# Other hand-over order in the last stage of a graph layer kernel on one Trainium2 core

## The chip, the cores and the metric

The program runs on one core of a Trainium2 chip. Its time is the device time of one execution in microseconds (us), launch to end. TensorE is written PE (its weight loads PEld), VectorE DVE, ScalarE ACT, GpSimd POOL, SyncE SP. The engines run their own instruction streams in order and meet only at semaphores.

## The reference

Two layers of a graph network over 3125 nodes of 256 features and 50000 edges. Each layer adds, to the node features x, an edge aggregation and an attention mix of the normalised rows, and then a mixture of 8 experts of the normalised rows. The change lies in the second layer, whose end the reference computes as follows (the aggregation sums `x[src]` per destination and divides by the degree):

```python
    out = jnp.concatenate([x, agg], axis=-1) @ weight          # _L1_gnn_ref
    out = out / jnp.linalg.norm(out, axis=-1, keepdims=True)
    return out + bias
...
    feat = jnp.mean(x, axis=0)                                  # _L1_ffn_ref, one batch: feat is x
    w = jax.nn.softmax(feat @ Wr + br, axis=-1)
    h = jnp.einsum('bfd,edh->bfeh', x, W1) + b1
    h = jax.nn.relu(_bn(h, g1, be1, m1, v1))
    h = jnp.einsum('bfeh,ehk->bfek', h, W2) + b2
    h = jax.nn.relu(_bn(h, g2, be2, m2, v2))
    y = jnp.einsum('bfeh,ehd->bfed', h, Wo) + bo
    return jnp.einsum('bfed,fe->bfd', y, w)
...
    x = x + _L1_gnn_ref(xn, ...) + _L1_mix_ref(xn[None], ...)[0]
    x = x + _L1_ffn_ref(_layernorm(x, axis=-1)[None], ...)[0]
```

`_bn(h, g, b, m, v)` is `g * (h - m) * rsqrt(v + 1e-3) + b`, for each expert and each of 256 channels. Every node passes through all 8 experts here.

## The kernel before

The 3125 rows are 25 tiles of 125 rows (`NT`, `TP`), in 5 groups of 5 (`NG`, `GT`). Seven stages follow one another; `stage_end(n)` makes all engines meet. Nothing is scheduled by a tool: each engine's program is written out by hand, and semaphore counts say how far the other engines must be. Matrix products keep float32 precision by three products of a high and a low half (`hi_lo_products`, its matmuls are all on line 529).

**Stage 6** holds the first layer's routed experts (32 units), then makes the second layer's normalised rows, stores them in a table in device memory, and gathers them back by edge (POOL, `x_rows`, line 980) for the aggregation; the attention mix runs beside it. On POOL the order there is: gathers of the first experts' results (`cg`, line 971), a wait until the table is stored, then the gathers of `x_rows`.

**Stage 7** is the stage of the change. It has two parts.

*The tile loop*, t = 0 to 24, with a step of its own on each engine. PE at step t: `out_product(t)` (10 matmuls: the aggregation's weights, into banks `pb[t % 2]` and `pa[t % 3]`), `turn_out(t - 4)` (two transposes of the normalised tile `hn` into `pt`), `gate_product(t - 6)` (six small matmuls into `pg` for the routing logits). ACT at step t: a copy of `pb` to `g1` (line 2011), `hn` of tile t - 4 (line 2017), the square sum of tile t - 1 (line 2024), the high half `xT` of tile t - 5 (line 2028). DVE at step t: `out_add(t)` (line 3140), `out_rows(t - 2)` (lines 3146 to 3150: adds the row into z and takes its mean and variance), `out_lower(t - 5)` (line 3156), and after every fifth tile `logits` (line 3162). POOL at step t: `out_root(t)` (line 1000, the root of the square sum), `row_root(t - 2)` (lines 1005 and 1006, the root of the variance). At some steps the loop also holds work for the experts: the batch norms' constants (`norms_first`, a power on POOL at line 1015, `norms_last`) and the split of the first expert's weights in a high and a low half (POOL, lines 1018 and 1020). `gate_product` of the first tile of a group waits until `logits` has read the group before out of `pg`.

*The expert layers*: 8 experts e, each in 10 units m (`UNITS`): group g, and u = 0 for its first three tiles or u = 1 for its last two. `unit_a` is the first product of a unit, `unit_b` the second, `unit_d` the third. PE's order at m is `unit_a(m + 1)`, `unit_d(m - 1)` without its last tile, `unit_b(m)`, `unit_d(m - 1)`'s last tile. After a and b, ACT applies norm and relu into `gf` (line 2037) and copies the high half to `act9` (line 2040), DVE makes the low half (line 3204). `unit_d`'s result is added into z by DVE with the routing weight (line 2776). The sum of the experts' biases, one product of the routing weights with `bo`, is made in layer e = 0, between the units: `turn_weights` (line 1686) and three `bias_product` (line 1692) for each group, all through the one bank `pg`, each waiting for DVE to have added the one before (`add_bias`, line 3230). While a layer runs, POOL splits the weights of a later one (`split_expert`, lines 937 and 939).

The wait at the end of `unit_b`, and what it counts:

```python
            pe.wait_ge(s["up_ps"], F_B(m) + 2)
            pe.nop().then_inc(s["act_used"], 2)
```

`up_ps` counts finished groups of a and b on PE itself, so PE waits here for the results of its own `unit_b`; `act_used` tells ACT that buffers of `act9` are free.

Of the kernel before, what the change touches and what calls it, by code (L numbers as in the profile page):

```python
# [25 lines left out]
P = 128  # L26
# [121 lines left out]
def build(nc, ctx, a, out):  # L148
# [44 lines left out]
    hn = sb("hn", [TP, GT, D])  # L193
    hT = [sb(f"hT{k}", [P, H, GT, TS], R32) for k in range(2)]
# [209 lines left out]
    s8 = ExitStack()  # L404
    ohs1 = sb("ohs1", [P, WS], F32, s8)
    iow1 = sb("iow1", [P, WS], F32, s8)
    s8.close()
# [201 lines left out]
    def _(sp):  # L609
# [126 lines left out]
        for e in range(NE):  # L736
# [2542 lines left out]
```

## Time and profile before

| what | value |
| --- | --- |
| runs | 3131.37 us median of 3 (3128.07 to 3131.99) |
| profiled execution | 3128.32 us, its span 3126.6 us (1.7 us lie around the span) |
| busy share of the span | PE 84%, PEld 76%, DVE 56%, ACT 44%, POOL 36% |
| mean granted TensorE clock | 0.872 of 2.4 GHz |
| tile loop, first product to first unit | 2483.3 to 2596.1 us |
| expert layers, first unit to last store | 2596.1 to 3126.6 us |

All times in rows are microseconds from the span's start. The span is what the profiler saw of one execution; differences worked out in it are taken off the median of the runs. The granted clock is the share of 2.4 GHz that TensorE was given in a stretch; it has two levels, 1.2 and 2.4 GHz, so 0.8 means a mixture.

### The profile page before, as it was taken

The page shows a single profiled execution, that of the slowest core. Times are in us where ns is not written, and L with a number is a line of the kernel's source. Part 1 is how long each engine was busy: PE and PEld are TensorE (multiplying, and loading weights), DVE is VectorE, ACT ScalarE, POOL GpSimd, SP SyncE. Part 2 cuts the span into 40 slices and gives each one's busy share as a digit, 9 for nine tenths or more (in the row PEclk, how much of TensorE's full clock was granted, in tenths as well). Part 3 has the DMA queues.
Part 4 walks back from the last instruction along what each step waited for, and adds up shares of the span by engine and source line. Part 5 has one row for each costly group of instructions (what it writes and reads, how often), then busy time and mean ns, then how long its engine had stood idle before and what let it go on. Part 6 is the DMA issues. An engine that isn't in the chain of part 4 may idle for free.

```text
span 3126.6 us, 46981 instructions
## 1 busy us (share of the span) xinstructions
PE 2616.0 (84%) x16167; PEld 2388.8 (76%) x16167; DVE 1747.2 (56%) x4272; ACT 1382.5 (44%) x3168; POOL 1113.5 (36%) x1235
## 2 busy tenths in 40 slices
PE   6778997999799879698669991778798877899998
PEld 5668996899699879655568880777788756788888
DVE  4666785777677766677861216443333353455554
ACT  3325654565455545499312222110111234477666
POOL 1313541544245336500002216777677541000100
PEclk9879998999799999899759995666666788899999
DMA  4211111112111202322134445333333400000001
GB/s 103 77 28 28 47 42 56 39 42 58 43 39 43 63 23 59 89 77 72 49 114 135 141 123 158 101 99 103 90 103 103 83 17 11 11 11 11 11 1 42
DMA packets 151115, 198.90 MB, mean 64 GB/s; under 512 B 55309, under 2 KB 112381, under 8 KB 150754
## 3 DMA queue, kind: packets, MB, share of 16 engines
q0 software_dynamic: 37088, 94.23, 11.6%
q1 hardware_dynamic: 113794, 101.67, 11.3%
q8 instruction: 133, 2.18, 0.3%
q14 instruction: 100, 0.82, 0.1%
HBM read 162.21 MB, written 33.62 MB: 63 GB/s over the span
## 4 chain that ended last, share of the span: by engine, by line
PE 33%; POOL 7%; issue 5%; DVE 3%; ACT 2%; DMA 2%; DVEq 0%; POOLq 0%; SPq 0%; ACTq 0%; PEldq 0%
PE pb L529 11%; POOL x_rows L980 6%; PE pa L529 4%; PE pb L1474 4%; PE pa L1485 3%; PE pt L529 2%; PE pg L1528 2%; PE pt L1528 2%; POOL cg L971 1%; PE pg L1485 1%; PE pa L1622 1%; DMA x_rows<-table,srcT 1%; ACT gf L2037 1%; PE pa L1407 1%; PE pg L529 1%
## 5 line engine op out<-in xcount | busy, mean ns | idle before, releaser
L857 POOL DMA_INDIRECT gat<-table,srcT x400 | 408.9, 1022 | 358.2 <-DVE m L2451 258.9
L980 POOL DMA_INDIRECT x_rows<-table,srcT x392 | 388.7, 992 | 140.1 <-issue 110.6
L529 PE MATMUL pa<-w,act 128*125 128x256 f32 x2400 | 357.9, 287 | 10.2 <-DVE act L2210 10.1
L529 PE MATMUL pb<-hT,w 128*128 128x378 f32 (+1 forms) x1920 | 347.7, 319 | 3.7 <-DVE hT L2286 3.7
L529 PEld LDWEIGHTS pa<-w,act 128*125 128x125 f32 x2400 | 314.8, 187 | 14.6 <-DVE act L2210 14.6
L3204 DVE TENSOR_TENSOR act<-gf,act 128x378 fp32r<-128x378 f32 (+1 forms) x320 | 174.3, 545 | 252.5 <-ACT act L2040 252.1
L529 PEld LDWEIGHTS pb<-hT,w 128*128 128x128 f32 x1920 | 297.7, 195 | 6.7 <-DVE hT L2286 5.3
L2037 ACT ACTIVATE gf<-pb,bne 128x378 f32<-128x378 f32 (+1 forms) x320 | 194.5, 608 | 183.2 <-PE pb L529 167.7
L2210 DVE TENSOR_TENSOR act<-gf,act 128x378 fp32r<-128x378 f32 (+1 forms) x360 | 173.4, 484 | 172.5 <-ACT act L1767 170.6
L1764 ACT ACTIVATE gf<-pb,b1s 128x378 f32<-128x378 f32 (+1 forms) x320 | 165.9, 518 | 112.0 <-PE pb L529 102.4
L1946 ACT ACTIVATE ohx<-ohx,ex 128x48 f32<-128x48 f32 x800 | 183.2, 320 | 6.7 <-DVE ohx L2648 6.7
L1767 ACT ACTIVATE act<-gf 128x378 fp32r<-128x378 f32 (+1 forms) x360 | 168.4, 468 | 11.4
L529 PE MATMUL pb<-xT,fw 128*128 128x378 f32 (+1 forms) x960 | 158.7, 314 | 4.1 <-ACT gf L2037 4.0
L1528 PE MATMUL pg<-oh,x_rows 128*128 128x48 f32 x784 | 139.9, 336 | 26.1 <-DMA x_rows<-table,srcT 22.3
L529 PE MATMUL pb<-act,fw 128*128 128x378 f32 (+1 forms) x960 | 159.9, 317 | 0.0
L1528 PEld LDWEIGHTS pg<-oh,x_rows 128*128 128x128 f32 x784 | 133.2, 255 | 34.0 <-DMA x_rows<-table,srcT 26.8
L2040 ACT ACTIVATE act<-gf 128x378 fp32r<-128x378 f32 (+1 forms) x320 | 149.6, 467 | 10.1
L529 PEld LDWEIGHTS pb<-xT,fw 128*128 128x128 f32 x960 | 144.6, 193 | 10.9 <-ACT gf L2037 6.2
L529 PEld LDWEIGHTS pb<-act,fw 128*128 128x128 f32 x960 | 147.5, 196 | 3.8 <-issue 3.8
L937 POOL CAST fw<-fraw 128x1536 fp32r<-128x1536 f32 x7 | 10.3, 1468 | 389.4 <-DVE z L2776 389.4
L962 POOL DMA_INDIRECT xtok<-table,tabi x64 | 60.7, 948 | 236.8 <-PE pt L1463 145.9
L1974 ACT ACTIVATE hid<-pb,b1u 128x256 f32<-128x256 f32 x128 | 60.6, 474 | 172.0 <-PE pb L1474 172.0
(470 smaller groups left out, 5574.6 us busy)
## 6 DMA issues: line engine op xcount, KB each, us to landing
e<-in_L_ffn_W_dram SPq DMA_DIRECT2D x40, 512.0 KB, 4.5
spill<-m SPq DMA_DIRECT2D x80, 170.0 KB, 1.9
msg<-spill SPq DMA_DIRECT2D x40, 340.0 KB, 2.9
yslots<-yo SPq DMA_DIRECT2D x64, 128.0 KB, 2.0
w1r<-in_L_mix_W_dram SPq DMA_DIRECT2D x7, 1024.0 KB, 4.9
gat<-table,srcT POOLq DMA_INDIRECT x400
x_rows<-table,srcT POOLq DMA_INDIRECT x392, 2.7
table<-hn SPq DMA_DIRECT2D x10, 560.0 KB
```

The source lines that it names most:

```text
L529: mm = nc.tensor.matmul(ps, lhs(l), rhs(r), start=first and n == 0, stop=last and n == 2)
L857: pool.indirect_dma_start(out=gat[:, i % 2, c, :], out_offset=None, in_=table0, in_offset=bass.IndirectOffsetOnAxis(ap=srcT[:, i * GC + c: ...
L980: pool.indirect_dma_start(out=x_rows[:, n % UB, c, :], out_offset=None, in_=table1, in_offset=bass.IndirectOffsetOnAxis(ap=srcT[:, n * UC ...
L1474: last = nc.tensor.matmul(pb[:, f % 2, 0:UT], e1[:, u % 3, k, f * P:(f + 1) * P], xtT[:, u % 2, k, :], start=k == 0, stop=k == H - 1)
L1528: last = nc.tensor.matmul(win_bank(n)[:, h * W:(h + 1) * W], x_rows[:, b, c, h * P:(h + 1) * P], oh1[:, b, c, :], start=c == 0, stop=c == ...
L1764: nc.scalar.activation(gf[:, f % 2, 0:n], pb[:, f % 2, 0:n], func, bias=bias, scale=scale).then_inc(s["gf_done"], 1)
L1767: nc.scalar.activation(act_[0][:, f % 4, 0:n], gf[:, f % 2, 0:n], ACT.Copy).then_inc(s["f_hi"], 1)
L1946: last = nc.scalar.mul(ohx[:, b, c, h, :], ohx[:, b, c, MH, :], ex[:, n * CG + c, h:h + 1])
L2037: nc.scalar.activation(gf[:, f % 2, 0:n], pb[:, f % 2, 0:n], ACT.Relu, bias=bias, scale=scale).then_inc(s["gf_done"], 1)
L2040: nc.scalar.activation(act9[0][:, slot, 0:n], gf[:, f % 2, 0:n], ACT.Copy).then_inc(s["f_hi"], 1)
L2210: nc.vector.tensor_tensor(act_[1][:, f % 4, 0:n], gf[:, f % 2, 0:n], act_[0][:, f % 4, 0:n], ALU.subtract).then_inc(s["f_lo"], 1)
L3204: nc.vector.tensor_tensor(act9[1][:, slot + f, 0:n], gf[:, f, 0:n], act9[0][:, slot + f, 0:n], ALU.subtract).then_inc(s["f_lo"], 1)
```

## The change

In the tile loop the steps of ACT, DVE and POOL are reordered. ACT's step t becomes `hn(t - 4)`, `xT(t - 5)`, square sum of t - 1, copy of t. DVE's becomes `logits`, `out_lower(t - 5)`, `out_add(t)`, `out_rows(t - 2)`. POOL's becomes `row_root(t - 2)`, `out_root(t)`. POOL's split of the first expert's weights is cut into six pieces of 256 columns, in steps 12 to 17. The batch norms' constants leave the loop for stage 6: SP loads ten contiguous rows blocks (`bnraw`) there in place of ten element-wise loads in stage 7, PE transposes them after the first experts' last unit, DVE copies them out, POOL takes the power between the `cg` gathers and the wait for the table, DVE finishes them in the first group of window sums. In the expert layers the wait at the end of `unit_b` goes, with its count (`unit_d` now counts 4 instead of 2, and ACT's waits follow), and the 20 bias items move from layer 0 to layers 1 and 2, one to each unit (m = 10 to 29).

```diff
@@ names of units @@
+    bias_items = {UNITS + 4 * g + k: (g, k) for g in range(NG) for k in range(4)}
@@ SP, stage 6 and stage 7 @@
+        for n in range(2):
+            for k, name in enumerate(("g", "be", "m", "v", "b")):
+                p9(bnraw[(n * 5 + k) * NE:(n * 5 + k + 1) * NE, :], a[f"L1_ffn_{name}{n + 1}"])
         sp.wait_ge(s["tab_go"], past["tab_go"] + 1)
...
-        for n in range(2):
-            for k, name in enumerate(("g", "be", "m", "v", "b")):
-                p9(bnp[:, n, k, :], a[f"L1_ffn_{name}{n + 1}"].rearrange("e (h p) -> p (e h)", p=P), True)
@@ POOL, stage 6 @@
+        pool.wait_ge(s["bn_go"], 1)
+        nc.gpsimd.tensor_tensor(bnp[:, :, 3, :], bnp[:, :, 3, :], bnh[:, :, :], ALU.pow).then_inc(s["bn_go"], 1)
         pool.wait_ge(s["t1_st"], 32 * NG + 16)
@@ POOL, tile loop @@
         for t in range(NT + 2):
+            if t >= 2:
+                row_root(t - 2)
             if t < NT:
                 out_root(t)
-            if t >= 2:
-                row_root(t - 2)
-            if t == 10:
-                pool.wait_ge(s["bn_go"], 1)
-                nc.gpsimd.tensor_tensor(bnp[:, :, 3, :], bnp[:, :, 3, :], bnh[:, :, :], ALU.pow).then_inc(s["bn_go"], 1)
-            if t == 14:
+            k = t - 12
+            if 0 <= k < 3 * H:
                 pool.wait_ge(s["f_ld0"], 32 + 48)
-                me.link(pool, nc.gpsimd.tensor_copy(fw[0][:, 0], fraw[:, 0]))
-            if t == 18:
-                me.link(pool, nc.gpsimd.tensor_tensor(fw[1][:, 0], fraw[:, 0], fw[0][:, 0], ALU.subtract))
+                me.link(pool, nc.gpsimd.tensor_copy(fw[0][:, 0, k], fraw[:, 0, k]))
+                me.link(pool, nc.gpsimd.tensor_tensor(fw[1][:, 0, k], fraw[:, 0, k], fw[0][:, 0, k], ALU.subtract))
@@ PE, expert layers @@
-            pe.wait_ge(s["up_ps"], F_B(m) + 2)
-            pe.nop().then_inc(s["act_used"], 2)
...
-                    mm.then_inc(s["act_used"], 2)
+                    mm.then_inc(s["act_used"], 4)
...
-            if e == 0 and u == 0:
-                turn_weights(g)
             if m:
                 unit_d(m - 1, first_tiles(m - 1))
-            if e == 0 and u == 1:
-                bias_product(g, 1)
+            if m in bias_items:
+                q, k = bias_items[m]
+                if k == 0:
+                    turn_weights(q)
+                else:
+                    bias_product(q, k - 1)
             unit_b(m)
             if m:
                 unit_d(m - 1, last_tile(m - 1))
-            if e == 0:
-                bias_product(g, 2 * u)
@@ ACT, tile loop (hn and xT stand first, the square sum and the copy last) @@
-            if t < NT:
-                act.wait_ge(s["y_ps"], Y_AGG + t + 1)
-                nc.scalar.activation(g1[:, t % G_RING, :], pb[0:TP, t % 2, 0:D], ACT.Copy).then_inc(s["act9"], 1)
             if 4 <= t < NT + 4:
...
+            if t < NT:
+                act.wait_ge(s["y_ps"], Y_AGG + t + 1)
+                nc.scalar.activation(g1[:, t % G_RING, :], pb[0:TP, t % 2, 0:D], ACT.Copy).then_inc(s["act9"], 1)
@@ DVE, stage 6 @@
+        dve.wait_ge(s["pe_go"], 12 + RR)
+        me.link(dve, nc.vector.tensor_copy(bnp[:, :, :, :].rearrange("p n k (e h) -> p (n k) e h", h=H),
...
@@ DVE, tile loop @@
         for t in range(NT + 6):
+            if t > 6 and (t - 6) % GT == 0:
+                logits((t - 6) // GT - 1)
+            if 5 <= t < NT + 5:
+                out_lower(t - 5)
             if t < NT:
                 out_add(t)
             if 2 <= t < NT + 2:
                 out_rows(t - 2)
-            if 5 <= t < NT + 5:
-                out_lower(t - 5)
-            if t > 6 and (t - 6) % GT == 0:
-                logits((t - 6) // GT - 1)
-            if t == 9:
-                norms_first()
-            if t == 13:
-                norms_last()
@@ DVE, expert layers (after lower_b(m)) @@
+            if m in bias_items:
+                q, k = bias_items[m]
+                if k == 0:
+                    keep_weights(q)
+                else:
...
+                    add_bias(q, k - 1)
```

ACT's rows in the middle of the tile loop, before the change: a step begins with the copy to `g`.

```order
L2011 ACTIVATE g<-pb 125x256
L2017 ACTIVATE hn<-z,w_nr,w_rs 125x256
L2024 ACTIVATE g_sq,ss<-g 125x256
L2028 ACTIVATE xT<-pt 128x2x125
L2011 ACTIVATE g<-pb 125x256
```

And with the change:

```order
L2021 ACTIVATE hn<-z,w_nr,w_rs 125x256
L2026 ACTIVATE xT<-pt 128x2x125
L2033 ACTIVATE g_sq,ss<-g 125x256
L2036 ACTIVATE g<-pb 125x256
L2021 ACTIVATE hn<-z,w_nr,w_rs 125x256
```

The copy, which waits for PE's `out_product(t)`, moved from the front of the step to its end, so `hn` of tile t - 4 no longer stands behind it.

PE's rows at the start of the expert layers, before the change, from `unit_a(0)` on: products of the bias (`pg`) stand between all three products of a unit.

```order
L529 MATMUL pb<-xT,fw 128x378 x12
L529 MATMUL pb<-xT,fw 128x252 x12
L1686 MATMUL pg<-ident,lg 40x125
L529 MATMUL pb<-act,fw 128x378 x12
L1692 MATMUL pg<-be,cwT 125x512
L529 MATMUL pb<-xT,fw 128x378 x12
L529 MATMUL pa<-fw,act 125x256 x12
L1692 MATMUL pg<-be,cwT 125x512
L529 MATMUL pb<-act,fw 128x252 x12
L529 MATMUL pa<-fw,act 125x256 x6
L1692 MATMUL pg<-be,cwT 125x256
```

With the change the same place on PE has none of them:

```order
L532 MATMUL pb<-xT,fw 128x378 x12
L532 MATMUL pb<-xT,fw 128x252 x12
L532 MATMUL pb<-act,fw 128x378 x12
L532 MATMUL pb<-xT,fw 128x378 x12
L532 MATMUL pa<-fw,act 125x256 x12
L532 MATMUL pb<-act,fw 128x252 x12
L532 MATMUL pa<-fw,act 125x256 x6
```

The bias rows went to layers 1 and 2; there PE's rows of units 10 to 12 read, with the change:

```order
L1693 MATMUL pg<-ident,lg 40x125
L532 MATMUL pb<-act,fw 128x378 x12
L532 MATMUL pt<-fw,act 125x256 x6
L532 MATMUL pb<-xT,fw 128x378 x12
L532 MATMUL pa<-fw,act 125x256 x12
L1699 MATMUL pg<-be,cwT 125x512
L532 MATMUL pb<-act,fw 128x252 x12
L532 MATMUL pa<-fw,act 125x256 x6
L532 MATMUL pb<-xT,fw 128x252 x12
L532 MATMUL pt<-fw,act 125x256 x6
L1699 MATMUL pg<-be,cwT 125x512
```

One bias row stands in each unit, with a whole unit of products between it and the next, where in layer 0 up to three stood in two units.

## Rows read from the trace of the kernel before

**Rows 1.** Stages: length, busy PE, PEld, DVE, ACT, POOL, granted clock, DMA share, GB/s.

```profile
2499.40:2582.40 83.00, 61.01 (x324) 49.58 (x324) 40.72 (x137) 27.80 (x90) 32.66 (x57) 0.82 0.08 20
2582.40:2596.10 13.70, 10.14 (x53) 9.61 (x53) 6.85 (x23) 5.93 (x17) 8.76 (x12) 0.62 0.03 7
2596.10:2707.50 111.40, 86.52 (x438) 70.69 (x439) 41.41 (x90) 46.65 (x89) 0.00 (x0) 0.88 0.02 7
2707.50:3113.10 405.60, 380.64 (x2673) 362.71 (x2671) 219.09 (x447) 283.05 (x556) 30.83 (x12) 1.00 0.05 14
```

**Rows 2.** Timeline, one step of the tile loop: start, length, instruction, idle time before.

```profile
2506.67 0.39 ACT L2011 ACTIVATE g<-pb 125x256 f32<-125x256 f32 x1 [2.09 <-PE pa L1622]
2506.95 0.59 ACT L2017 ACTIVATE hn<-z,w_nr,w_rs 125x256 f32<-125x256 f32 x1
...
2507.59 0.43 PE L1633 MATMUL pt<-ident,hn 125*128 125x125 f32 x2 [0.96 <-ACT hn L2017]
...
2508.44 0.95 PE L529 MATMUL pb<-awo,xT 128*125 128x256 f32 x6
...
2508.53 0.54 POOL L1005 TENSOR_TENSOR w_rs<-w_ve,w_half 125x1 f32<-125x1 f32 x1
...
2508.86 0.15 DVE L3150 TENSOR_SCALAR w_ve<-w_mv 125x1 f32<-125x1 f32 x1
...
2509.15 0.19 POOL L1006 TENSOR_TENSOR w_nr<-w_nm,w_rs 125x1 f32<-125x1 f32 x1
...
2510.29 0.38 ACT L2011 ACTIVATE g<-pb 125x256 f32<-125x256 f32 x1 [2.08 <-PE pa L1622]
```

**Rows 3.** Timeline of PE, two out_products with nothing between them.

```profile
2489.52 1.05 PE L529 MATMUL pb<-awo,xT 128*125 128x256 f32 x6
...
2491.09 1.06 PE L529 MATMUL pb<-awo,xT 128*125 128x256 f32 x6
```

**Rows 4.** Timeline of PE, a gate_product that opens a group.

```profile
2520.49 0.79 PE L529 MATMUL pg<-gw,xT 128*125 128x8 f32 x6 [1.57 <-DVE lg L3162]
```

**Rows 5.** Timeline of PE, expert layers, unit_a of the first two units.

```profile
2596.12 5.68 PE L529 MATMUL pb<-xT,fw 128*128 128x378 f32 x24
```

**Rows 6.** Timeline of PE, expert layers, two units (one group) and the next start.

```profile
2902.54 2.25 PE L529 MATMUL pb<-xT,fw 128*128 128x378 f32 x12
...
2906.04 1.57 PE L529 MATMUL pb<-act,fw 128*128 128x252 f32 x12
...
2907.91 0.95 PE L529 MATMUL pa<-fw,act 128*125 128x256 f32 x6 [0.30 <-PE pb L529]
...
2908.70 1.58 PE L529 MATMUL pb<-xT,fw 128*128 128x252 f32 x12
...
2910.12 0.88 PE L529 MATMUL pt<-fw,act 128*125 128x256 f32 x6
...
2910.83 2.26 PE L529 MATMUL pb<-act,fw 128*128 128x378 f32 x12
...
2913.39 0.94 PE L529 MATMUL pt<-fw,act 128*125 128x256 f32 x6 [0.30 <-PE pb L529]
...
2914.16 2.23 PE L529 MATMUL pb<-xT,fw 128*128 128x378 f32 x12
```

**Rows 7.** Groups by line, the bias sum: busy, mean ns, idle before, releasers.

```profile
L1692 PE MATMUL pg<-be,cwT 40*125 40x512 f32 (+1 forms) x30 | 14.6, 568 | 11.5 <-DVE z L3230 11.3
...
L1686 PE MATMUL pg<-ident,lg 125*40 125x125 f32 x5 | 1.5, 308 | 10.6 <-DVE z L3230 8.1 <-DVEq L3236 2.5
```

**Rows 8.** Timeline: POOL beside DVE (two layers' rows), and POOL's power and gathers.

```profile
2892.70 3.66 POOL L939 TENSOR_TENSOR fw<-fraw,fw 128x1536 fp32r<-128x1536 f32 x1
...
2893.38 3.40 DVE L3204 TENSOR_TENSOR act<-gf,act 128x378 fp32r<-128x378 f32 x1 [0.35 <-ACT act L2040]
...
2520.19 5.44 POOL L1015 TENSOR_TENSOR bnp<-bnp,bnh 128x32 f32<-128x32 f32 x1
...
1955.94 0.95 POOL L980 DMA_INDIRECT x_rows<-table,srcT  x1 [11.61 <-DMA table<-hn]
```

More of the change, by code:

```diff
@@ L193, in build @@
     hn = sb("hn", [TP, GT, D])
+    s0 = ExitStack()
+    bnraw = sb("bnraw", [2 * 5 * NE, D], F32, s0)
+    bnp = sb("bnp", [P, 2, 5, NE * H], F32, s0)
+    bns = sb("bns", [P, NE, 4, H], F32, s0)
+    bnh = sb("bnh", [P, 2, NE * H], F32, s0)
+    ohs1 = sb("ohs1", [P, WS], F32, s0)
+    iow1 = sb("iow1", [P, WS], F32, s0)
+    s0.close()
     hT = [sb(f"hT{k}", [P, H, GT, TS], R32) for k in range(2)]
@@ L403, in build @@
     s7.close()
[L404 to L407, printed above, removed]
     s78.close()
@@ L1505, in _ @@
             expert_down(u, f)
+        pe.wait_ge(s["p9_ld"], 32 + 16 * 10)
+        for h in range(H):
+            last = nc.tensor.transpose(pb[:, 0, h * P:h * P + 2 * 5 * NE], bnraw[:, h * P:(h + 1) * P], ident[0:2 * 5 * NE, 0:2 * 5 * NE])
+        last.then_inc(s["pe_go"], 1)
         for g in range(NG):
@@ L2018, in _ @@
                                      ).then_inc(s["hn_ready"], 1)
+            if t >= 5:
+                n = t - 5
+                act.wait_ge(s["t_ps"], GT + T_FFN1 + n + 1)
+                nc.scalar.activation(xT[0][:, n // GT, :, n % GT * TS:n % GT * TS + TP],
+                                     pt[:, n % 2, 0:H * P].rearrange("p (h c) -> p h c", h=H)[:, :, 0:TP], ACT.Copy).then_inc(s["t_hi"], 1)
             if 1 <= t < NT + 1:
@@ L2038, in hidden9 @@
             act.wait_ge(s["gf_done"], F + 3)
-            act.wait_ge(s["act_used"], free)
+            if free is not None:
+                act.wait_ge(s["act_used"], free)
             nc.scalar.activation(act9[0][:, slot, 0:n], gf[:, f % 2, 0:n], ACT.Copy).then_inc(s["f_hi"], 1)
@@ L2053, in act_a @@
             for f in range(2):
-                hidden9(F_A(m) + f, f, 2 * u + f, SUB[u][1] * TS, bne[:, e % 2, 1, f:f + 1], bne[:, e % 2, 0, f:f + 1],
-                        F_FFN1 + 4 + (2 if m == 2 else max(0, 4 * (m - 2))))
+                hidden9(F_A(m) + f, f, 2 * u + f, SUB[u][1] * TS, bne[:, e % 2, 1, f:f + 1], bne[:, e % 2, 0, f:f + 1], None)
         def act_b(m):
@@ L2060, in act_b @@
                 hidden9(F_B(m) + f, f, 4 + 2 * u + f, SUB[u][1] * TS, bne[:, e % 2, 3, f:f + 1], bne[:, e % 2, 2, f:f + 1],
-                        F_FFN1 + 4 * m + 2)
+                        F_FFN1 + 4 * m if m >= 2 else None)
         act_a(0)
@@ L3028, in _ @@
                 me(nc.vector.tensor_tensor(bsum[:, 2, :], bsum[:, 0, :], bsum[:, 1, :], ALU.add))
-                dve.wait_ge(s["p9_ld"], 32 + 32)
+                dve.wait_ge(s["p9_ld"], 32 + 16 * 12)
                 split([w[:, :, :] for w in gw], gwf[:, :, :])
+                dve.wait_ge(s["bn_go"], 2)
+                me(nc.vector.tensor_tensor(bnp[:, :, 0, :], bnp[:, :, 0, :], bnp[:, :, 3, :], ALU.mult))
+                me.link(dve, nc.vector.tensor_tensor(bnp[:, :, 4, :], bnp[:, :, 4, :], bnp[:, :, 2, :], ALU.subtract))
+                me.link(dve, nc.vector.tensor_tensor(bnp[:, :, 4, :], bnp[:, :, 4, :], bnp[:, :, 0, :], ALU.mult))
+                for n in range(2):
+                    by_e = [bnp[:, n, k, :].rearrange("p (e h) -> p e h", h=H) for k in (0, 1, 4)]
+                    me(nc.vector.tensor_copy(bns[:, :, 2 * n, :], by_e[0]))
+                    me(nc.vector.tensor_tensor(bns[:, :, 2 * n + 1, :], by_e[2], by_e[1], ALU.add))
+                me.join(dve)
+                dve.nop().then_inc(s["bn_go"], 1)
                 dve.wait_ge(s["pe7"], 1)
@@ L3218, in add_unit @@
                 if i == SUB[u][1] - 1:
-                    done = F_FFN1 + 4 * m + (10 if m + 1 < NE * UNITS else 8)
+                    done = F_FFN1 + 4 * m + 8
                 add_weighted(Y_EXP1 + e * NT + t0 + i, unit_banks[u][i], e, t0 + i, done)
@@ L3253, in _ @@
             lower_b(m)
-            if e == 0 and u == 1:
-                add_bias(g, 1)
+            if m in bias_items:
[3 more added lines that the diff above has]
+                else:
+                    before, left = SUB[(m - 1) % 2]
+                    dve.wait_ge(s["y_used"], Y_EXP1 + 3 + (m - 1) // 2 * GT + before + left - 1)
+                    add_bias(q, k - 1)
             if m:
```

40 lines of the change are left out of this document (7 added, 33 removed).

## Prediction

> **What bounds the kernel now.** I read the page first (the table above), then the stages by windows, then the timeline of one period in each stage, then the groups by line. The page's shares average seven stages; only the windows show where PE idles [rows 1]. From 2707.5 us on, layers 1 to 7 run with PE busy 380.64 of 405.60 us at the full granted clock: PE is the bound. The tile loop (here from tile 6's copy to tile 24's) has PE busy 61.01 of 83.00 us at a mean clock of 0.82, so there PE waits and is also slowed. Layer 0 takes 111.40 us for the products that a later layer makes in about half of that, at 0.88.
>
> *Tile loop.* One period is 3.62 us, from copy to copy (2506.67 to 2510.29) [rows 2]. It closes in a ring: `out_product` ends, ACT copies it, only then makes `hn` of an older tile (0.59, done at 2507.54), PE has stood idle 0.96 for that and turns it at 2507.59, makes the gate product and starts the next `out_product` at 2508.44. `hn` needs nothing of that copy; it only stands behind it on ACT. Besides, PE waits 1.57 for `logits` where a group opens [rows 4]; there are four such places (tiles 5, 10, 15 and 20).
>
> *Layers.* In a group of two units (2902.54 to 2914.16, 11.62 us) PE stops twice, after each `unit_b`, 0.30 on its own result [rows 6]. The stop costs more than the 0.30 shown: `unit_b` of 252 columns takes 1.87 to the next start (2906.04 to 2907.91), the same twelve matmuls without a stop 1.42 (2908.70 to 2910.12). In layer 0 the bias products idle PE 11.5 and 10.6 us, nearly all of it until DVE has emptied `pg` [rows 7].
>
> **The change, part by part.**
>
> 1. *Order in the tile loop.* With `hn` first, what is left of the ring is PE's own work. `turn_out` and `gate_product` take 0.85 (2507.59 to 2508.44) [rows 2]. An `out_product` followed at once by the next takes 1.57 (2489.52 to 2491.09) [rows 3]; that is the row for it, since turn and gate no longer wait for its result. Sum 2.42 a tile. Do the other engines allow it? DVE is busy 40.72 / 18 = 2.26 a tile, ACT 1.54, POOL 1.81 [rows 1]. All are below 2.42, DVE by little. The long dependence, now, is copy of tile t, variance of tile t - 2 (2508.86 + 0.15, so 2.34 after the copy's start), POOL's root (2508.53 to 2509.34, 0.81), `hn` (0.59) [rows 2]: 3.7 us, against two periods or 4.8 until PE wants that tile. So PE becomes the bound, if it has the full clock. 18 tiles x 2.42 = 43.6, against 83.0: **39.4 gained**. In this is that the `logits` wait goes: DVE now reads `pg` before the step's other work, which leaves 0.1 or 0.2 of the 1.57 at four places; I take 0.4 off for it: 39.0. POOL's six pieces (five us of work, as in the two whole ones) bring POOL to 2.4 a tile for six tiles; hidden by the margin of 1.1 in the dependence above; uncovered they cost at most 6 x 0.8 = 4.8.
>
>    I take the loop to hold the full clock: its mean of 0.82 [rows 1] is a mixture of both levels, the step of [rows 2] ran at the upper one, and the lower one set in behind waits such as that of [rows 4], which go.
>
> 2. *The drain of the loop.* After tile 24's copy, 13.70 us pass until the first unit [rows 1]. With the new order three tiles' variances (22, 23, 24) follow one another on DVE, about 1.8 each with the low half between them, then root 0.81, `hn` 0.59, two transposes, two halves and the gate product: 5.8 + 0.9 + 0.6 + 1.3 + about 1.0 = 9.6. **4.1 gained.**
>
> 3. *No own wait in a unit.* For one group: 1.87 - 1.42 = 0.45 at the 252-column unit; 2.56 - 2.08 = 0.48 at the 378-column one (2910.83 to 2913.39, against 3.50 - 1.42 for `unit_a` of 378 from 2902.54, whose 3.50 to 2906.04 holds two tiles of 0.71); the tile after each stop restarts in 0.79 and 0.77 instead of 0.71, 0.14 together [rows 6]. That is 1.07 of 11.62, so 10.55 a group. Layers 1 to 7 have 35 groups: 37.5. What could be late next is the low half for `unit_d`, since ACT and DVE get half a microsecond less for each unit; ACT's load rises to 283.05 / 371 = 0.76 of the time, DVE's to 0.65 with the bias adds, so no engine takes over by load. One place is known to be late: while POOL subtracts (3.66), a DVE subtraction beside it takes 3.40 instead of 0.55 [rows 8]. POOL has six such splits in layers 1 to 7 (12 instructions, 30.83 us, [rows 1]). PE already loses something there; at most it loses the half group's gain again, 0.53 each: 3.2. **34.3 gained.**
>
>    The Trainium skill (TensorE: Matmul & The Clock Gate, section on what happens when a matmul is issued) says that a matmul's drain overlaps the next matmul in a stream, and puts the drain near 175 ns. By that an estimate for 70 stops would be 12 us in place of 37.5. The rows here show 0.45 to 0.54 a stop, refill included; the sum goes by them.
>
> 4. *Bias sum out of layer 0.* Layer 0 then is five groups of 10.55 = 52.8, plus 2.2 for the first 24 matmuls at the lower clock (5.68 instead of 3.5, [rows 5, 6]), plus the 2.5 that PE waits for the softmax before the first weight turn, which I leave in [rows 7]: 57.5. In layers 1 and 2 the products cost their busy time, 14.6 + 1.5 = 16.1, with no wait if each has a whole unit (over 5 us) for DVE to empty `pg`. 111.4 - 57.5 - 16.1 = **37.8 gained**. This holds layer 0's own five groups of point 3, and its return to the full clock.
>
> 5. *Batch norms in stage 6.* In the loop they cost nothing that can be seen, since PE was waiting. In stage 6 they cost: ten loads on SP before a wait for the unit table, where SP has nothing else; two transposes and a copy after the last unit, while the `cg` gathers are awaited; seven small DVE operations, at most 1 us, beside gathers that bound that stretch; and POOL's power, 5.44, before the gathers of `x_rows`. POOL idles 11.61 there until the table is stored [rows 8], so the power fits. **0**; bounds 0 and 5.4 + 1.0.
>
>    The Trainium skill (SBUF — State Buffer, section on who interferes with whom) says that a DVE operation with two SBUF inputs and a GpSimd operation that reads SBUF take one port pair as an exclusive lock for the whole instruction. The pair of rows at 2892.7 agrees [rows 8]. By the rule the power could hold up the last adds of the `cg` rows, which are on the way to the table; that is the upper bound above.
>
> Sum: 39.0 + 4.1 + 34.3 + 37.8 = 115.2. The profiled span 3126.6 becomes 3011.4; the profiled execution's 3128.32 becomes 3013.1, and the median of the runs, 3131.37, becomes **3016**. About 0.2%, 6 us, is what a measurement of this kernel can tell from no change.
>
> **The rivals.**
>
> *The loop stays at the lower clock.* For it: 0.82 and 0.62 now [rows 1], and PE's work there is short matmuls. Against: the idle 0.96 and 1.57 go. At 1.2 GHz the period is at most twice 2.42: 43.6 more, 3059; for half of the tiles 3038. Chance 0.13.
>
> *The stop is paid elsewhere.* `unit_d` or the next `unit_a` waits for ACT or DVE in place of PE's own result. If only the shown 0.30 of each stop returns, layers 1 to 7 gain 21 instead of 37.5: 3032; if nothing does, with layer 0's five groups, 3016 + 34.3 + 5.4 = 3056. For it: the low halves are the last to come. Against: the loads above. Chance 0.14.
>
> *POOL blocks DVE in every tile.* `out_root(t)` now follows `row_root(t - 2)` and can fall on DVE's add into z, which reads two tiles of SBUF. DVE then has 2.26 + 0.54 = 2.8 (the 0.54 of a root in [rows 2]), and the period follows DVE: 18 x 0.4 = 7, with the pieces' 4.8 up to 3028. This is what the exclusive lock of the page on SBUF in the Trainium skill would do here. Against: whichever is late shifts the other, and the margin is 1.1. Chance 0.08.
>
> *Slower: the denser layers lower the granted clock.* Place: the expert layers, which then take 57.5 + 405.6 - 34.3 + 16.1 = 444.9 at full clock. To eat 115.2 they would need 560, so it decides at a mean clock of 0.79; at 0.75 the time would be 3164. For it: the clock did vary in this stage. Against: it read 1.00 over 405.6 us with PE busy 94% [rows 1], and it fell after waits, not after dense work. Chance 0.03.
>
> *Nothing to measure*, several of the gains failing together: 0.02.
>
> **How the numbers follow.** The forecast has 0.60 and its own range is 3004 to 3030: below by a drain and unit stops that pay a little more, above by the pieces, the power and the DVE operations uncovered (4.8 + 6.4). The range takes in the lower clock for most of the loop and the stop paid elsewhere: 3003 to 3055. Faster by over 0.2%: 0.95; within 0.2%: 0.02; slower: 0.03.
>
> **What would show it.** Step 1: copies of `pb` about 2.4 apart, PE's transposes without a wait for `hn`, a mean clock near 1. Step 2: under 10 us from the last copy to the first `unit_a`. Step 3: no wait of PE on its own product, groups of 10.55. Step 4: layer 0 near 57 us, bias products without idle time. Step 5: the first `x_rows` gather at the same time as before, within 1 us. I am wrong most of all if DVE, whose 2.26 a tile leaves little, sets the loop's pace, or if the clock does not rise.

## The result, and the profile after

The changed kernel takes **3020.78 us** (median of 8 runs, 3014.56 to 3025.88), the kernel before, run beside it, 3129.22 (8 runs): a ratio of 0.9652, 95% interval 0.9641 to 0.9662, so 108 us are gained. Forecast were 3016 and a gain of 115.

The profiled execution took 3026.61 (span 3024.9), 6 above the median. That lies ahead of the last stage: `cg`'s first gather starts at 1885.91 us against 1879.33 before, and over the twelve kernels run below, three of them with stage 6 as before, it starts anywhere from 1875.5 to 1886.4. The last stage itself, once its loop runs, repeats to 0.1 us. So I compare stretches: from tile 6's copy in the loop to the end of the span it was 627.13 us before (2499.42 to 3126.55) and is **519.68** now (2505.21 to 3024.89), 107.4 less.

The stages by windows answer to [rows 1]: the loop from tile 6's copy to tile 24's, the drain, layer 0, layers 1 to 7, with the same columns.

```profile
2505.21:2549.93 44.72, 44.50 (x324) 40.91 (x323) 38.39 (x130) 29.28 (x93) 29.28 (x67) 1.00 0.06 19
2549.93:2561.65 11.72, 9.35 (x52) 8.92 (x51) 6.61 (x23) 4.71 (x13) 8.63 (x12) 0.66 0.01 2
2561.65:2620.81 59.16, 57.76 (x404) 57.26 (x404) 31.42 (x71) 45.52 (x88) 0.11 (x1) 0.95 0.04 14
2620.81:3011.13 390.32, 381.68 (x2707) 368.42 (x2706) 231.34 (x466) 282.92 (x556) 31.00 (x12) 1.00 0.05 14
```

| stretch | before | after | gained | forecast |
| --- | --- | --- | --- | --- |
| loop, tile 6's copy to tile 24's | 83.0 | 44.7 | 38.3 | 39.0 |
| drain | 13.7 | 11.7 | 2.0 | 4.1 |
| layer 0 | 111.4 | 59.2 | 52.2 | 53.9 |
| layers 1 to 7, bias items in them | 405.6 | 390.3 | 15.3 | 18.2 |
| from there to the end | 13.4 | 13.8 | -0.3 | none |

(Forecast for layer 0 is 111.4 - 57.5, for the layers 34.3 - 16.1. The loop's first six tiles are left out: from PE's first product to tile 6's copy they take 13.9 us in this execution and 15.5 in some of the kernels that are the same there.) The loop has PE busy 44.50 of 44.72 us at the full clock: PE became its bound. One step of it, answering to [rows 2]:

```profile
2507.40 0.38 ACT L2036 ACTIVATE g<-pb 125x256 f32<-125x256 f32 x1 [0.20 <-PE pa L1630]
...
2507.99 0.95 PE L532 MATMUL pb<-awo,xT 128*125 128x256 f32 x6
...
2508.22 0.49 DVE L3167 SCALAR_TENSOR_TENSOR z<-g,ssr,z 125x256 f32<-125x256 f32 x1
...
2508.47 0.60 ACT L2021 ACTIVATE hn<-z,w_nr,w_rs 125x256 f32<-125x256 f32 x1 [0.68 <-POOL w_nr L1012]
...
2509.64 0.38 PE L1641 MATMUL pt<-ident,hn 125*128 125x125 f32 x2
...
2510.43 0.95 PE L532 MATMUL pb<-awo,xT 128*125 128x256 f32 x6
...
2510.60 0.54 POOL L1006 TENSOR_TENSOR ssr<-ss,w_half 125x1 f32<-125x1 f32 x1
2510.66 0.48 DVE L3167 SCALAR_TENSOR_TENSOR z<-g,ssr,z 125x256 f32<-125x256 f32 x1
```

`hn` is done at 2509.07, 0.57 before PE turns it, and PE shows no idle time; product follows product after 2.44. DVE's add into z takes 0.47 to 0.49 in all 18 tiles, also beside a root of POOL that has begun before it (the last two rows), so no root blocks it. In the drain PE waits again (same columns):

```profile
2551.40 0.43 PE L1641 MATMUL pt<-ident,hn 125*128 125x125 f32 x2 [0.74 <-ACT hn L2021]
2551.59 0.80 PE L532 MATMUL pg<-gw,xT 128*125 128x8 f32 x6
2553.85 0.68 PE L1641 MATMUL pt<-ident,hn 125*128 125x125 f32 x2 [1.46 <-ACT hn L2021]
2554.30 1.39 PE L532 MATMUL pg<-gw,xT 128*125 128x8 f32 x6
...
2557.87 3.92 PE L532 MATMUL pg<-gw,xT 128*125 128x8 f32 x18
2561.65 6.25 PE L532 MATMUL pb<-xT,fw 128*128 128x378 f32 x24
2569.31 2.33 PE L532 MATMUL pb<-act,fw 128*128 128x378 f32 x12 [1.40 <-ACT gf L2044]
```

Behind the wait of 1.46 the same six gate matmuls take 1.39 instead of 0.80: that is the level of 1.2 GHz, and it lasts into the first units. One group of layer 0 follows; its rows answer to [rows 6]:

```profile
2584.28 1.57 PE L532 MATMUL pa<-fw,act 128*125 128x256 f32 x12
2585.69 1.57 PE L532 MATMUL pb<-act,fw 128*128 128x252 f32 x12
2587.10 0.88 PE L532 MATMUL pa<-fw,act 128*125 128x256 f32 x6
...
2594.79 1.57 PE L532 MATMUL pa<-fw,act 128*125 128x256 f32 x12
```

No row has idle time; from 2584.28 to 2594.79 it is 10.51 us, against 11.62. The bias products, by line, in answer to [rows 7], lost all their idle time:

```profile
L1699 PE MATMUL pg<-be,cwT 40*125 40x512 f32 (+1 forms) x30 | 14.7, 569 | 0.0
L1693 PE MATMUL pg<-ident,lg 125*40 125x125 f32 x5 | 1.4, 271 | 0.0
```

What is left to lose is at POOL's splits, once in each of layers 1 to 6. Here is the timeline around one, and below it the least, median and longest time of DVE's low halves, in ns:

```profile
2862.51 5.05 DVE L3203 TENSOR_TENSOR act<-gf,act 128x378 fp32r<-128x378 f32 x2 [0.74 <-ACT act L2048]
...
2863.48 3.67 POOL L943 TENSOR_TENSOR fw<-fraw,fw 128x1536 fp32r<-128x1536 f32 x1
...
2867.64 0.56 ACT L2044 ACTIVATE gf<-pb,bne 128x252 f32<-128x252 f32 x1 [2.22 <-DVE act L3203]
...
2868.26 0.97 PE L532 MATMUL pb<-xT,fw 128*128 128x252 f32 x6 [1.77 <-ACT gf L2044]
```

```profile
L3203 DVE TENSOR_TENSOR act<-gf,act x320: 404/542/3833, 2565.3 to 3017.6; 128x378 fp32r<-128x378 f32 x80, 128x252 fp32r<-128x252 f32 x80
```

Two low halves need 5.05 us beside POOL's subtraction; ACT waits for them, and PE for ACT, 1.77 us where it lost 0.66 in the kernel before. It is 1.77 in layers 3 to 6; in layers 1 and 2, which hold the bias products, PE loses 0.72 and 0.86 there. Last, POOL in stage 6, in answer to [rows 8]:

```profile
1951.14 5.47 POOL L980 TENSOR_TENSOR bnp<-bnp,bnh 128x32 f32<-128x32 f32 x1
...
1962.71 1.03 POOL L987 DMA_INDIRECT x_rows<-table,srcT  x1 [6.09 <-DMA table<-hn]
```

The power eats 5.5 of the 11.61 us that POOL waited, and 6.09 are left. From `cg`'s first gather to that of `x_rows` it is 76.80 us, before 76.62.

### The profile page after: what moved, and what is told of

Read it like the earlier page. It is cut to its first block, busy times and chain, and to the rows that moved or that the text cites. A ratio compares the mean times of both kernels' runs of the same rounds, so it can differ in the third digit from the quotient of the medians.

```text
span 3024.9 us, 46768 instructions
## 1 busy us (share of the span) xinstructions
PE 2578.7 (85%) x16169; PEld 2379.0 (79%) x16169; DVE 1747.9 (58%) x4273; ACT 1384.0 (46%) x3168; POOL 1116.1 (37%) x1245
## 4 chain that ended last, share of the span: by engine, by line
PE 32%; POOL 8%; issue 4%; DVE 3%; DMA 2%; ACT 1%; DVEq 0%; SPq 0%; ACTq 0%; POOLq 0%
PE pb L532 10%; POOL x_rows L987 6%; PE pa L532 4%; PE pb L1478 4%; PE pa L1489 3%; PE pt L532 2%; PE pt L1536 2%; PE pg L1536 2%; POOL cg L976 1%; DMA x_rows<-table,srcT 1%; DVE act L3203 1%; PE pg L1489 1%; PE pa L1411 1%; PE pb L1441 1%; PE pb L1536 1%
## 5 line engine op out<-in xcount | busy, mean ns | idle before, releaser
L1536 PE MATMUL pg<-oh,x_rows 128*128 128x48 f32 x784 | 142.9, 341 | 20.9 <-DMA x_rows<-table,srcT 17.1
L1478 PE MATMUL pb<-xtT,e 128*128 128x256 f32 x512 | 132.7, 382 | 0.0
```

The costliest lines, as they stand in the source:

```text
L1478: last = nc.tensor.matmul(pb[:, f % 2, 0:UT], e1[:, u % 3, k, f * P:(f + 1) * P], xtT[:, u % 2, k, :], start=k == 0, stop=k == H - 1)
L1536: last = nc.tensor.matmul(win_bank(n)[:, h * W:(h + 1) * W], x_rows[:, b, c, h * P:(h + 1) * P], oh1[:, b, c, :], start=c == 0, stop=c == ...
```

## The experiments

All twelve change the kernel before or the changed kernel. The times are medians; "last stage" is the stretch from tile 6's copy to the end in the profile of each, 627.13 before and 519.68 after. It is the sharper measure, since most of the spread of the times lies ahead of it.

| run | time | ratio to before, 95% | last stage |
| --- | --- | --- | --- |
| before, only the wait gone | 3099.44 | 0.9897 (0.9871 to 0.9922) | 598.40 |
| before, only the loop's order | 3099.07 | 0.9896 (0.9872 to 0.9920) | 600.72 |
| before, only the bias moved | 3094.84 | 0.9889 (0.9871 to 0.9907) | 596.14 |
| after, ACT's old order | 3042.64 | 0.9721 (0.9701 to 0.9741) | 539.94 |
| after, logits late | 3036.06 | 0.9709 (0.9692 to 0.9725) | 533.10 |
| after, wait back | 3040.31 | 0.9718 (0.9700 to 0.9736) | 540.60 |
| after, wait for the first result | 3019.75 | 0.9649 (0.9632 to 0.9666) | 519.61 |
| after, wait and nop | 3037.61 | 0.9707 (0.9687 to 0.9727) | 540.60 |
| after, nop alone | 3018.91 | 0.9656 (0.9633 to 0.9680) | 519.60 |
| after, wait and counting nop | 3055.47 | 0.9770 (0.9733 to 0.9806) | 554.92 |
| after, splits in pieces | 3005.81 | 0.9609 (0.9592 to 0.9625) | 506.66 |
| the same, first unit in the drain | 3002.01 | 0.9597 (0.9579 to 0.9615) | 503.37 |

### The parts one by one

**Only the wait gone.** `unit_b`'s wait and count go from the kernel before, and ACT's and DVE's counts follow.

```diff
-            pe.wait_ge(s["up_ps"], F_B(m) + 2)
-            pe.nop().then_inc(s["act_used"], 2)
...
-                    mm.then_inc(s["act_used"], 2)
+                    mm.then_inc(s["act_used"], 4)
...
```

> The kernel before with one edit: the wait of PE at the end of unit_b goes, with its count. The prediction's theory (a stop costs 0.45 to 0.54 us, of which the trace shows 0.30 as idle) has groups of 10.55 instead of 11.62 us in layers 1 to 7, less about 1 us a layer at POOL's split: 32 us there. Layer 0 stays bound by the emptying of pg and gains 0 to 5. So 3129 becomes 3092 to 3097. Rival 1, only the drain of about 0.18 us per stop is saved (70 stops): 3117. Rival 2, the stop moves to ACT or DVE: 3119 to 3129, with a new wait of PE on gf or act in every group.

The last stage fell by 28.7. From the first sum of layer 1 to the last of all it gained 30.4 (402.3 to 371.9); layer 0 lost 1.6. The first row is the kernel before, the second this one, both from the first unit to the first sum of layer 1:

```profile
2596.12:2719.16 123.04, 97.56 (x510) 81.17 (x510) 48.65 (x100) 53.15 (x101) 5.13 (x2) 0.89 0.02 6
```

```profile
2599.74:2724.42 124.68, 100.97 (x510) 86.04 (x510) 49.55 (x100) 53.42 (x101) 5.13 (x2) 0.83 0.02 6
```

The stops went, but the granted clock fell from 0.89 to 0.83 (up to layer 0's first sum, which came 3.0 us later, to 0.67), and the products waited for `pg` as before, 22.7 us against 22.1. The time is 2 us above what was expected; both rivals fall, neither 12 us nor none.

**Only the loop's order.** The kernel before with the loops of ACT, DVE and POOL reordered; power and whole split stay where they were.

```diff
         for t in range(NT + 2):
+            if t >= 2:
+                row_root(t - 2)
             if t < NT:
                 out_root(t)
-            if t >= 2:
-                row_root(t - 2)
             if t == 10:
...
```

> The kernel before with the new order of the tile loop on ACT, DVE and POOL alone; the batch norms' power (5.44 us on POOL) and the split of expert 0 in two whole operations (1.46 and 3.45) stay in the loop. Theory: PE becomes the bound at 2.45 us a tile, and now the long POOL operations show, since the chain from a tile's copy to hn has about 1 us of margin: power and split together cost 5 to 10 us in the loop, with the clock after them perhaps lower. Loop and drain gain 31 to 36: 3093 to 3098. Rival 1, the order alone is enough and the long operations stay hidden: 41 gained, 3088. Rival 2, without the moves the loop gains little, since POOL's 5.44 stops it and the lower clock stays: 3115 or more.

The last stage fell by 26.4. Loop and drain gained 30.9, at the lower edge of what was expected, and layer 0's first sum came 4.2 later. From tile 6's copy to tile 24's it took 54.05 us in place of 44.72, at a clock of 0.91. The power stands in the ring's way:

```profile
2509.48 5.43 POOL L1015 TENSOR_TENSOR bnp<-bnp,bnh 128x32 f32<-128x32 f32 x1
...
2515.73 0.60 ACT L2014 ACTIVATE hn<-z,w_nr,w_rs 125x256 f32<-125x256 f32 x1 [4.47 <-POOL w_nr L1006]
...
2516.39 0.43 PE L1633 MATMUL pt<-ident,hn 125*128 125x125 f32 x2 [3.09 <-ACT hn L2014]
```

PE waits 3.09 for it and 1.61 behind the whole split, 4.7 of the 9.3 us between the two loops; the other 4.6 are left to the lower clock. So the moves of the norms and the six pieces, which look like housekeeping, are worth 9.3 us once the loop is tight; in the slow loop of before their cost was hidden.

**Only the bias moved.** The kernel before with `bias_items`, wait kept.

```diff
-            if e == 0 and u == 0:
-                turn_weights(g)
...
+            if m in bias_items:
+                q, k = bias_items[m]
+                if k == 0:
+                    turn_weights(q)
+                else:
+                    bias_product(q, k - 1)
...
```

> The kernel before with the 20 bias items in layers 1 and 2 and nothing else. Theory: layer 0 falls from 123 us (first unit to the first sum of layer 1) to about 76, and layers 1 and 2 rise by 15 together: 32 gained, 3097. Rival, the lower clock of layer 0 is not the waits' doing and stays: layer 0 at 0.88 would still take some 85, 23 gained, 3106. If the products' cost were the same wherever they stand: 3129.

The last stage fell by 31.0. Layer 0, from the first unit to the first sum of layer 1, took 75.3 us at a clock of 0.98 (123.04 at 0.89 before):

```profile
2596.44:2671.72 75.28, 69.77 (x470) 65.73 (x471) 38.92 (x81) 52.54 (x101) 5.11 (x2) 0.98 0.03 10
```

Layers 1 and 2 rose by 9.0 and 6.8. The three parts alone give 28.7 + 26.4 + 31.0 = 86.1; the change gives 107.4. The 21.3 between stand in three places. The loop has 10.7: the 9.3 above, and 1.4 by which the loop, though not touched, was slower than before in the runs of the wait and of the bias. The rest of layer 0 has 3.5: from its first sum to that of layer 1 the missing wait is worth 4.9 once the bias is gone (61.3 us here, 56.4 in the changed kernel), and gained 1.4 alone. The start of layer 0 has 7.2: from the first unit to the first sum it took 16.6 us before, but 19.6 with the wait's edit alone and 20.9 with the order alone, at a mean clock of 0.67 and 0.66 in place of 0.89.

### The tile loop and the clock

**ACT's old order** in the changed kernel: the copy of tile t ahead of `hn` again, and `xT` behind the square sum.

```diff
         for t in range(NT + 5):
+            if t < NT:
+                act.wait_ge(s["y_ps"], Y_AGG + t + 1)
+                nc.scalar.activation(g1[:, t % G_RING, :], ...)
             if 4 <= t < NT + 4:
...
```

> The changed kernel with ACT's old order in the tile loop: the copy of tile t stands ahead of hn and of the rest again. Theory: the ring over hn closes again at 3.6 us a tile in place of 2.45, 24 tiles x 1.17 = 28 more: 3049 if the clock stays at full speed, since the waits for logits are not back. Rival, the idle 0.96 of each tile alone brings the lower clock: some 40 to 50 more, 3061 to 3071. If the order of ACT did not matter (DVE's order does it): 3021.

The ring closed again, at 3.62 us a tile (65.23 / 18), with 0.96 idle in each; the last stage rose by 20.3 (28 were expected: the first six tiles don't run into the ring).

```profile
2502.31:2567.54 65.23, 47.94 (x324) 39.65 (x324) 40.96 (x132) 27.69 (x91) 29.45 (x66) 1.00 0.04 13
```

The granted clock stayed at 1.00 with PE busy 48 of 65 us. The idle 0.96 of each tile did not bring the lower level.

**Logits late** in the changed kernel: at the end of DVE's step again.

```diff
-            if t > 6 and (t - 6) % GT == 0:
-                logits((t - 6) // GT - 1)
             if 5 <= t < NT + 5:
                 out_lower(t - 5)
...
                 out_rows(t - 2)
+            if t > 6 and (t - 6) % GT == 0:
+                logits((t - 6) // GT - 1)
```

> The changed kernel with logits at the end of DVE's step again, so that PE waits for it at four places (tiles 5, 10, 15 and 20). Theory of the clock: a wait of more than a microsecond after dense work is behind each lower stretch, so PE runs at 1.2 GHz after each of the four: 4 to 6 us of waits and 10 to 20 us at the lower clock, 3035 to 3047, mean clock of the loop under 0.9. Rival, the clock fell in the kernel before because every tile waited 0.96, and a single wait does nothing: 3025 to 3027, clock 1.00.

The last stage rose by 13.4; 12.0 of it in the loop, at a clock of 0.91. Three waits of 2.42 stand there; the fourth, 1.93, stands in the drain. The rows are the window and the second wait with its neighbours:

```profile
2493.33:2550.01 56.68, 49.41 (x324) 45.01 (x323) 38.35 (x130) 29.17 (x93) 28.93 (x67) 0.91 0.05 15
```

```profile
2520.03 0.38 PE L1641 MATMUL pt<-ident,hn 125*128 125x125 f32 x2
2522.83 0.79 PE L532 MATMUL pg<-gw,xT 128*125 128x8 f32 x6 [2.42 <-DVE lg L3183]
2525.76 0.62 PE L1641 MATMUL pt<-ident,hn 125*128 125x125 f32 x2
2526.04 1.40 PE L532 MATMUL pg<-gw,xT 128*125 128x8 f32 x6
```

The gate product takes 0.79 right behind the wait and 1.40 in the next tile: 1.2 GHz set in between. After the first of the three waits it did not. Waits cost 3 x 2.42 - 0.2 = 7.1; the other 4.9 are left to the lower clock. In the kernel before, the lower level sets in three times in the loop, at 2521, 2542 and 2566 us, each time within 1 us of a gate product that had waited for `logits` (2520.49, 2541.87 and 2566.05). So the ring alone left the clock at 1.00, the long waits alone brought 0.91, and the kernel before, with both, had 0.82: the lower level came with the waits for `logits`. POOL's order and DVE's other moves were not run by themselves.

### What a stop of PE costs

**Wait back** in the changed kernel, the wait without its count.

```diff
+            pe.wait_ge(s["up_ps"], F_B(m) + 2)
```

> The changed kernel with the wait of PE for its own two results back at the end of unit_b (the wait alone, not the old count). Theory: 0.45 to 0.54 us a stop, 80 stops, less where PE waits anyway at the splits: 33 to 40 more, 3054 to 3061. Rival, 0.18 a stop: 3035.

Only 20.9 came back, between the two expectations and outside both. A group takes 11.18, not 11.60 (two starts of the same product), and the rows show no idle time at the stop:

```profile
2847.47 1.57 PE L532 MATMUL pb<-act,fw 128*128 128x252 f32 x12
2849.10 0.97 PE L532 MATMUL pa<-fw,act 128*125 128x256 f32 x6
...
2858.65 1.57 PE L532 MATMUL pb<-act,fw 128*128 128x252 f32 x12
```

**Wait for the first result**, in the same place.

```diff
+            pe.wait_ge(s["up_ps"], F_B(m) + 1)
```

> The changed kernel with a wait at the same place, but for the first of unit_b's two results, whose matmuls are followed by the six of the second. Theory: what costs is that PE runs empty (the last result has to come out, and the next weights and matmuls to come in); a wait that is met while matmuls are still under way costs next to nothing: 3021 to 3026. Rival, any wait in that place holds back the issue of what follows: a good part of the 33 to 40 us of the full wait, 3035 or more.

519.61: nothing. A wait that is met while six matmuls are still under way is free. It is the emptied engine that costs, not the wait.

What, then, made up the rest in the kernel before? Three runs took its second instruction apart. **Wait and nop:**

```diff
+            pe.wait_ge(s["up_ps"], F_B(m) + 2)
+            pe.nop()
```

> The changed kernel with the wait for both own results and an empty instruction (nop) on PE behind it, as the kernel before had it, but without that instruction's count. The wait alone gave groups of 11.21 us, against 10.52 without and 11.60 in the kernel before. Theory: the instruction itself is the rest, 0.2 a stop: groups of 11.6, 15 us more than with the wait alone, about 3056. Rival, the rest came from the old counts, by which ACT waited for its buffers: groups stay at 11.2, 3040.

**Nop alone:**

```diff
+            pe.nop()
```

> The changed kernel with an empty instruction on PE at the end of unit_b and no wait. Theory A, the empty instruction costs by itself, because the matmuls behind it are not issued until it has passed: 0.2 a unit, 16 us, 3037. Theory B, it costs only behind a wait that has already let PE run empty, and here it passes while matmuls are under way: 3021.

**Wait and counting nop** (a semaphore that nobody waits for here):

```diff
+            pe.wait_ge(s["up_ps"], F_B(m) + 2)
+            pe.nop().then_inc(s["n_T"], 2)
```

> The changed kernel with the wait for both own results and behind it an empty instruction that raises a semaphore (one that nobody waits for in this stage), as in the kernel before, but without ACT's waits on that count. Layers 3.. to 7 take 53.7 us each in the changed kernel, 56.5 with the wait, 56.5 with the wait and an empty instruction without a count, 58.3 in the kernel before. Theory: the instruction that raises a semaphore is the rest, about 0.18 us a stop, since the matmuls behind it start only when it has passed: 58.3 a layer, 3051. Rival, the rest came from ACT's waits on the old counts: 56.5 a layer, 3038.

The empty instruction adds nothing to the wait (540.60, as with the wait alone) and costs nothing by itself (519.60). The one that raises a semaphore adds 14.3 (554.92), and with it layers 4 to 6 are those of the kernel before: 174.8 us against 174.8. Its rows show the stop as before:

```profile
2867.09 1.57 PE L532 MATMUL pb<-act,fw 128*128 128x252 f32 x12
2868.97 0.96 PE L532 MATMUL pa<-fw,act 128*125 128x256 f32 x6 [0.30 <-PE pb L532]
```

From start to start 1.88, against 1.63 with the wait alone and 1.41 without. ACT's old counts, the rival, are out of it. Of the 35.2 us that 80 stops of the old kind cost, 20.9 are the emptied engine and 14.3 the instruction that raises a count behind it. Whether that instruction costs anything without the wait was not run.

### POOL's splits and the drain

**Splits in pieces** in the changed kernel, experts 2 to 7.

```diff
-            split_expert(fraw[:, e % 2], [w[:, e % 2] for w in fw], ...)
+            pool.wait_ge(s[f"f_ld{e % 2}"], e // 2 * 48 + (32 + 48))
+            for k in range(3 * H):
+                pool.wait_ge(s["y_used"], Y_EXP1 + 3 - NT + e * NT + 3 * k)
+                me.link(pool, nc.gpsimd.tensor_copy(fw[0][:, e % 2, k], fraw[:, e % 2, k]))
+                me.link(pool, nc.gpsimd.tensor_tensor(fw[1][:, e % 2, k], ...))
...
```

> The changed kernel, and each split of experts 2 to 7 cut in six pieces of 256 columns, spread over the layer (each piece waits for three more sums of the layer). Theory: one whole subtraction (3.67) holds DVE so long that PE stops 1.77 us in each of six layers, some 2 us with what follows; a piece (0.73) holds DVE less than the slack of the ring, so PE does not stop: 12 us gained against the changed kernel, 3009. Rival, what counts is how long POOL subtracts in sum, six times 0.73 us: 3021, and DVE's low halves are late at each piece.

The last stage fell by 13.0, and no stop of PE of over 0.2 us is left from the second unit to the last group. A piece, and the low halves' times:

```profile
2797.09 0.40 POOL L1032 CAST fw<-fraw 128x256 fp32r<-128x256 f32 x1 [4.19 <-DVE z L2788]
2797.57 0.80 POOL L1033 TENSOR_TENSOR fw<-fraw,fw 128x256 fp32r<-128x256 f32 x1
```

```profile
L3208 DVE TENSOR_TENSOR act<-gf,act x320: 410/552/1031, 2556.3 to 2995.6; 128x378 fp32r<-128x378 f32 x80, 128x252 fp32r<-128x252 f32 x80
```

The longest is 1.03 us where it was 3.83. POOL's six splits take more in sum, 43.1 us in place of 31.0 (the subtractions 28.2 in place of 22.0), so the rival falls: what counts is how long one instruction holds DVE. The Trainium skill (SBUF — State Buffer, section on who interferes with whom) calls the port pair an exclusive lock for the whole instruction. The trace agrees: a low half lasts at most 3.83 us beside subtractions of 3.67, and at most 1.03 beside pieces of 0.72 to 1.09.

**First unit in the drain**, on top of the pieces.

```diff
+            if t == NT + 1:
+                pe.wait_ge(s["y_used"], Y_AGG + NT + 3)
+                unit_a(0)
             if 4 <= t < NT + 4:
                 turn_out(t - 4)
...
```

> The changed kernel with the splits in six pieces, and unit_a(0) made in the drain of the tile loop, where PE waits 0.74 and 1.46 us for hn (it needs only tiles 0 to 2, done long before). Theory: 12 of the 24 matmuls at the first units' place go, which took 3.1 us at the lower clock, and PE keeps its clock through the drain: 3 to 6 us less than with the pieces alone, 3000 to 3003; 11.73 us from the last copy to the first unit become some 9 plus the 12 matmuls. Rival, turning and gating the last tiles are only pushed back by the unit's 2.1 us: 3006.

The last stage fell by another 3.3, all of it between the last copy and the first sum (25.55 to 22.26 us); by the times alone (3002.01 against 3005.81) it can't be told apart from no gain, since the intervals overlap. The unit fills PE's second wait:

```profile
2543.87 2.32 PE L532 MATMUL pb<-xT,fw 128*128 128x378 f32 x12
2546.03 0.38 PE L1646 MATMUL pt<-ident,hn 125*128 125x125 f32 x2
...
2549.18 0.68 PE L1646 MATMUL pt<-ident,hn 125*128 125x125 f32 x2 [0.91 <-ACT hn L2028]
2549.51 3.92 PE L532 MATMUL pg<-gw,xT 128*125 128x8 f32 x18
```

The full clock holds two tiles longer, but behind the last wait, 0.91, it still falls, and the last 18 gate matmuls take 3.92 as before. This is the fastest version, at 0.9597 of the kernel before.

## Why the prediction was right, and where its sizes were off

The range held the time, and the five steps acted where the prediction put them. The sizes were too large in four of the five rows of the table, and the fifth lost 0.3: the stretch gained 107.4 where 115.2 were forecast. That the time of 3016 missed by only 4.8 is in part luck, since the three runs of the kernel before that it starts from had a median of 3131.37, and eight have 3129.22. Point by point:

**Step 1, the loop.** 2.42 a tile were forecast, 44.72 / 18 = 2.48 came, with a wait of 0.22 for `logits` left at one place and the clock at 1.00. The cover named for POOL (a margin of 1.1 us) is real but thin: `hn` was done 1.0 us before PE turned it at tiles 8 and 9, and 0.07 at tile 16, after the pieces of the split; without the moves, 9.3 us would have been lost. Of four waits for `logits` I had left 0.4 in sum; the kernel before shows three in this stretch (1.57, 1.57 and 1.40) and 0.24 at the fourth place, in the drain.

**Step 2, the drain.** This step was wrong by half: 2.0 gained, not 4.1. Its chain was right (z at 2550.74, 2552.51 and 2554.43, 1.8 and 1.9 apart), but it summed turns and gates at the full clock. PE waits 0.74 and 1.46 there, the clock falls, and the last 18 gate matmuls alone take 3.92, at the lower level; at the upper one, where a gate product takes 0.65 from its start to the next row's (2507.34 to 2507.99), it would be some 2.0. The two gate products of tiles 22 and 23 stand there too; the sum had one.

**Step 3, the units.** A group was put at 10.55 and takes 10.51 to 10.54. What was mis-sized is the loss at the splits: I allowed 0.53 each, as much as half a group had gained. Units alone gained 30.4, not 34.3. The group with a split takes 12.8 us before and 12.8 with the change (layers 4 to 6), so its whole gain is lost: PE's stop there grew from 0.66 to 1.77, since PE arrives earlier and POOL's 3.67 is as long as ever. Pieces gave 13.0 back, which is more than I had lost here, as they also save what the splits cost before and 1.5 us of lower clock (below). The reason given for the price of a stop was half the truth: I read it as the engine's own result and refill, but two fifths of it were the counting instruction. By the estimate from the drain of about 175 ns that the Trainium skill states (TensorE: Matmul & The Clock Gate, section on what happens when a matmul is issued), 70 stops would cost 12 us. The wait alone cost 20.9 for 80, 0.26 each; the estimate is too low here, and the measurement decides.

**Step 4, the bias.** Layer 0 took 59.2, not 57.5. The stretch holds two first products more than five groups and one third product less (2.08 + 1.41 - 2 x 0.71 = 2.1), which I had not counted; the first 24 matmuls take 6.25 instead of 5.68; and of the 2.5 for the softmax a wait of 1.40 is left. The products cost 15.8 us in layers 1 and 2 of the run with the bias alone, forecast 16.1; in the changed kernel they stand there without idle time.

**Step 5, the norms.** Nothing, as forecast: the power has 6.09 us of cover left.

**The rivals.** The lower clock did not stay (1.00 in the loop), the stop was not paid elsewhere in general, only at the splits, and DVE's adds were not blocked. The exclusive lock that the rival drew on held up no add here; it was the root that took longer, 0.73 to 0.82 in place of 0.54, in four of the five places where it began during an add. The denser layers kept the full clock with one exception: behind the wait of 1.77 at 2757.00 us it was 0.50 for 3.4 us, and layer 3 took 56.4 us in place of the 54.9 of the two layers after it. The same wait elsewhere left the clock alone.

## What to carry to other kernels

When a loop is tightened, look again at everything long that was hidden in its slack: here a 5.4 us power and a 3.5 us split would have cost 9 us, and a 3.7 us POOL subtraction costs PE more than before; cut such work into pieces shorter than the slack of the ring. An engine that waits for its own last result pays the emptying and refilling, not the wait: a wait for an older result cost nothing here, and with the count on the matmul itself, as in the changed kernel, the stop behind `unit_b` is gone. And a sum over a stretch needs the clock that PE will have there: after a long wait it can be the lower one.

## What the runs showed that I had not expected

- An empty instruction on PE was free in both places, but one that raises a semaphore behind a wait added 14.3 us over 80 units, 0.18 each. Why, no run here tells.
- Idle stretches of 0.96 in each of 18 tiles left the granted clock at 1.00, while it fell behind waits of 2.42 twice in three times.
- While the bias products stood in layer 0, taking the stops out gained nothing there: PE still waited 22.7 us for `pg`, and the clock fell from 0.89 to 0.83.
- The last stage repeats within 0.1 us (519.68, 519.61, 519.60 in three kernels that differ in nothing that costs), while `cg`'s first gather, ahead of it, starts anywhere from 1878.3 to 1886.4 in the same three. For a change in one stage the stretch in the profile tells far finer than the time.
